# Scaling W1 on VectorE instead of GpSimd

### What is the reference?

```python
h = jnp.einsum('bdc,cid->bci', x, W1) + b1[None]          # I = 128
h = (h - m1[None]) * (g1[None] * jax.lax.rsqrt(v1 + EPS)[None]) + be1[None]
h = jax.nn.relu(h)
y = jnp.einsum('bci,cdi->bcd', h, W2) + b2[None]
y = (y - m2[None]) * (g2[None] * jax.lax.rsqrt(v2 + EPS)[None]) + be2[None]
w = jax.nn.sigmoid(jnp.transpose(y, (0, 2, 1)))
```

### Which lines change?

The W1 lots, all but the first four of the second half, are scaled by VectorE. VectorE scales a lot just before it adds a group's product: one lot ahead of the prep that needs it. GpSimd keeps the packing, the scaling of W2 and those four W1 lots. W1 lots have a semaphore of their own, w1_scaled.

```diff
             pool.wait_ge(bn1_ready, 1)
-            scale1(0, 0, 0)
             for half in range(HALVES):
-                first = LEAD[half] // LOT
                 for j in range(CHUNKS):
                     for g in range(GROUPS):
-                        if j == 0 and g % LOT == 0 and first + g // LOT < LOTS:
-                            scale1(half, 0, first + g // LOT)
                         pack(half, j, 0, g)
                     for g in range(GROUPS):
-                        if g % LOT == 0:
-                            if j < LAST_J:
-                                scale1(half, j + 1, g // LOT)
-                            else:
-                                scale2(half, 0, g // LOT)
+                        if g % LOT == 0 and j == LAST_J:
+                            scale2(half, 0, g // LOT)
                         pack(half, j, LAST_T, g)
...
+            def scale1(half, j, q):
+                use = (LOTS // RAW) * (CHUNKS * 2 * half) + q // RAW + 1
+                dve.wait_ge(raw_loaded[q % RAW], (16 * LOTS // RAW) * j + 16 * use)
+                r = raw[q % RAW][:, :, :]
+                scales = s1t[:, q * LOT * GC:(q + 1) * LOT * GC]
+                nc.vector.tensor_tensor(r, r, scales.unsqueeze(2).to_broadcast([P, LOT * GC, P]),
+                                        ALU.mult).then_inc(w1_scaled, 1)
+
+            def scale_next(half, j, t, g):
+
+                if t == 0 and g == LAST_G:
+                    scale1(half, j + 1, 0)
+                if t == LAST_T and g % LOT == 0 and g // LOT + 1 < LOTS:
+                    scale1(half, j + 1, g // LOT + 1)
...
             dve.wait_ge(bn1_ready, 2)
+            scale1(0, 0, 0)
             dve.sem_inc(group_taken, MM_BANKS)
...
             for half in range(HALVES):
                 for t in range(TILES):
                     for g in range(GROUPS):
+                        first = LEAD[half] // LOT + g // LOT
+                        if t == 0 and g % LOT == 0 and first < LOTS:
+                            scale1(half, 0, first)
+                        scale_next(half, 0, t, g)
                         add_group(half, 0, t, g, shift1_of(g))
                         if half == 0 and t == LAST_T:
                             layer2_step(g)
                 with dve.Fori(1, LAST_J) as j:
                     for t in range(TILES):
                         for g in range(GROUPS):
+                            scale_next(half, j, t, g)
                             add_group(half, j, t, g, so_far(t, g))
```

More of the change, by code:

```diff
@@ L109, in squeeze_expand_gate_kernel @@
         raw_scaled = sem("raw_scaled")
+        w1_scaled = sem("w1_scaled")
         x_packed = sem("x_packed")
@@ L153, in lots, with lead_lots, scaled1, scaled2 @@
             return LOTS * j + (N_ITEMS // LOT * (2 * half + phase) + q + 1)
+        def lead_lots(half):
+            return LEAD[half] // LOT if half > 0 else 0
+        def scaled1(half, j, q):
+            return LOTS * j + CHUNKS * LOTS * half - lead_lots(half) + q + 1
+        def scaled2(half, k, q):
+            return LOTS * k + CHUNKS * LOTS * half + sum(lead_lots(n) for n in range(half + 1)) + q + 1
         def spreads(half, j, g):
@@ L249, in pack @@
                                       ).then_inc(x_packed, 1)
-            def scale1(half, j, q):
-                scale_lot(half, 0, j, q, s1t[:, q * LOT * GC:(q + 1) * LOT * GC])
             def scale2(half, k, q):
@@ L258, in scale2 @@
                           [:, q * LOT * GC:(q + 1) * LOT * GC])
-            pool.wait_ge(bn1_ready, 1)
-            scale1(0, 0, 0)
             for half in range(HALVES):
-                first = LEAD[half] // LOT
                 for j in range(CHUNKS):
                     for g in range(GROUPS):
-                        if j == 0 and g % LOT == 0 and first + g // LOT < LOTS:
-                            scale1(half, 0, first + g // LOT)
                         pack(half, j, 0, g)
                     for g in range(GROUPS):
-                        if g % LOT == 0:
-                            if j < LAST_J:
-                                scale1(half, j + 1, g // LOT)
-                            else:
-                                scale2(half, 0, g // LOT)
+                        if g % LOT == 0 and j == LAST_J:
+                            scale2(half, 0, g // LOT)
                         pack(half, j, LAST_T, g)
@@ L279, in _ @@
                 if half < HALVES - 1:
-                    for q in range(LEAD[half + 1] // LOT):
-                        scale1(half + 1, 0, q)
+                    for q in range(lead_lots(half + 1)):
+                        scale_lot(half + 1, 0, 0, q, s1t[:, q * LOT * GC:(q + 1) * LOT * GC])
         @block.tensor
@@ L297, in prep @@
                 if g % LOT == 0:
-                    pe.wait_ge(raw_scaled, lots(half, phase, j, g // LOT))
+                    q = g // LOT
+                    if phase == 1:
+                        pe.wait_ge(raw_scaled, scaled2(half, j, q))
+                    elif type(j) is int and j == 0 and q < lead_lots(half):
+                        pe.wait_ge(raw_scaled, scaled2(half - 1, CHUNKS, q))
+                    else:
+                        pe.wait_ge(w1_scaled, scaled1(half, j, q))
                 if type(j) is not int or items(half, phase, j, g) > len(banks):
```

### What did one profiled run look like?

How to read it: one execution, slowest core, us unless ns; L and a number is a source line. 1 busy time by engine, 2 the same in 40 slices (tenths; PEclk the granted TensorE clock), 3 DMA queues, 4 the chain that set the end, 5 groups by cost and what they waited for, 6 DMA issues and landing times.

```text
span 804.5 us, 17051 instructions
## 1 busy us (share of the span) xinstructions
PE 735.6 (91%) x6404; PEld 718.5 (89%) x6404; DVE 456.6 (57%) x684; ACT 455.9 (57%) x678; POOL 509.9 (63%) x390
## 2 busy tenths in 40 slices
PE   1979899999999999999959999999999998999993
PEld 0978799999999989999959989999999997999993
DVE  1227943443567777777624434344356775777772
ACT  1435445555777657575735554555677764565652
POOL 2879789899897060606048988989989615061300
PEclk9989999999999999999979999999999998999997
DMA  9688557856733598989994889785673367898677
GB/s 317 203 251 314 228 142 261 282 182 231 249 102 110 170 310 302 318 305 317 397 383 167 287 323 329 262 293 186 233 232 106 105 189 226 311 305 307 229 320 308
DMA packets 153611, 202.98 MB, mean 252 GB/s; under 512 B 4496, under 2 KB 137168, under 8 KB 137168
## 3 DMA queue, kind: packets, MB, share of 16 engines
q1 hardware_dynamic: 144096, 134.95, 52.6%
q10 hardware_dynamic: 9456, 67.21, 21.1%
HBM read 135.04 MB, written 67.11 MB: 251 GB/s over the span
## 4 chain that ended last, share of the span: by engine, by line
PE 56%; POOL 22%; DMA 12%; issue 6%; DVE 2%; SPq 1%; POOLq 0%; ACT 0%; DVEq 0%
PE bank L343 20%; PE bank L329 17%; DMA raw<-L_rec_W 12%; POOL raw L238 11%; POOL packed L247 11%; PE bank L291 9%; PE bank L302 7%; PE bank L312 2%; DVE t2p L659 1%; SPq L195 0%; SPq L168 0%; DVE h L562 0%; DVE spread L653 0%; POOLq L54 0%; DVE spread L652 0%
## 5 line engine op out<-in xcount | busy, mean ns | idle before, releaser
L247 POOL COPY packed<-slot 128x512 f32<-128x512 f32 x256 | 273.5, 1092 | 28.0 <-PE bank L291 28.0
L329 PE MATMUL bank<-turned,wt 128*128 128x128 f32 x2048 | 275.3, 278 | 2.5 <-DVE h L562 2.5
L329 PEld LDWEIGHTS bank<-turned,wt 128*128 128x128 f32 x2048 | 253.2, 195 | 3.5 <-issue 2.7
L434 ACT ACTIVATE wt<-bank 128x512 f32<-128x512 f32 x256 | 152.1, 597 | 175.4 <-PE bank L302 170.4
L343 PE MATMUL bank<-wt,h 128*128 128x128 f32 x2048 | 248.7, 277 | 0.0
L343 PEld LDWEIGHTS bank<-wt,h 128*128 128x128 f32 x2048 | 239.4, 193 | 1.7
L238 POOL TENSOR_TENSOR raw<-raw,s2t 128x1024 f32<-128x1024 f32 x64 | 121.0, 1900 | 164.5 <-DMA raw<-L_rec_W 164.5
L562 DVE TENSOR_TENSOR h<-bank,h 128x512 f32<-128x512 f32 x192 | 132.7, 692 | 159.9 <-PE bank L329 159.9
L429 ACT ACTIVATE turned<-bank 128x512 f32<-128x512 f32 x256 | 152.3, 595 | 104.4 <-PE bank L291 103.8
L592 DVE TENSOR_TENSOR slot<-bank,spread 128x512 f32<-128x512 f32 x224 | 154.9, 692 | 66.4 <-PE bank L343 66.2
L291 PE MATMUL bank<-ident,packed 128*128 128x128 f32 x1024 | 160.0, 280 | 28.9 <-POOL packed L247 26.2
(11 more groups left out here) (44 smaller groups left out, 51.6 us busy)
## 6 DMA issues: line engine op xcount, KB each, us to landing
slot<-r_x SPq DMA_DIRECT2D x64, 1024.0 KB, 8.1
raw<-L_rec_W SPq DMA_DIRECT2D x128, 512.0 KB, 6.6
out<-slot ACTq DMA_DIRECT2D x56, 1024.0 KB, 7.5
out<-spread ACTq DMA_DIRECT2D x8, 1024.0 KB, 7.2
spread<-L_rec_b SPq DMA_DIRECT2D x4, 32.0 KB, 5.8
spread<-L_rec_g SPq DMA_DIRECT2D x4, 32.0 KB, 5.5
spread<-L_rec_be SPq DMA_DIRECT2D x4, 32.0 KB, 4.7
spread<-L_rec_m SPq DMA_DIRECT2D x4, 32.0 KB, 4.5
```

The lines of the kernel that those rows point to most:

```text
L247: nc.gpsimd.tensor_copy(packed_of(half, j, t, g)[:, :, :], x_tile(half, t)[:, :, g * GC:(g + 1) * GC].rearrange("p d c -> p c d")).then_in ...
L329: mm = nc.tensor.matmul(mm_bank[g % MM_BANKS][:, c * P:(c + 1) * P], wt_c[:, g * GC + c, :], turned[g % 2][:, c, :], start=True, stop=True)
L434: nc.scalar.activation(wt[:, g * BANK:(g + 1) * BANK], banks[g % len(banks)][:, :], ACT.Copy).then_inc(prep_copied, 1)
```

### What were the times without the change?

| | before |
|---|---|
| time, median of 3 | 803.53 us |
| the profiled execution: time | 806.35 us |
| the profiled execution: span of the core | 804.5 us |
| TensorE matmuls busy | 735.6 us (91%) |
| VectorE busy | 456.6 us (57%) |
| ScalarE busy | 455.9 us (57%) |
| GpSimd busy | 509.9 us (63%) |
| mean granted TensorE clock | 0.977 |

### What was expected?

GpSimd was taken to set TensorE's pace in tile 1 of the squeeze phase. Gains of 4 us (first chunk), 7.5 us (five later chunks) and 3 us (start of second half) make 14.5 us: 789 us, range 779 to 801.

### Did it help?

The edit saved 4.2% of the run time.

The changed kernel takes 771.58 us (median of 4 runs, 768.8 to 772.6), against 803.02 us for the kernel before (4 runs). The ratio is 0.9584, with a 95% interval of 0.9538 to 0.963: 31.4 us faster, where 14.5 us were forecast. That is outside the range, on the fast side.

The account below looks back on a forecast made before the run.

Parts of the forecast that it names:

- the first chunk: Squeeze phase, first chunk: 17 us of matmuls lacking in its first two stretches, of which only 4 us were counted as gain.
- the five later chunks in which W1 is prepared: The other five chunks with a successor: about 1.5 us gained in each, 7.5 us together.
- the start of the second half: Start of the second half, where packing waited behind a lot: 3 us gained.
- the last expand phase: Expand phase: forecast to be unchanged.
- GpSimd sets the pace in tile 1: Tile 1, squeeze phase: a pair of groups costs GpSimd 4.09 us against TensorE's 3.65; after the change GpSimd needs 2.2 us.
- the loads of the last lots remain: First chunk: most of the 17 us won't come back, partly because the last lots' loads remain; 4 us counted.
- VectorE during the second batch norm: At 60 to 100 us VectorE is already busy 33.67 of 40 us; some seven scalings add 10 us, making it the bottleneck.
- The two engines shut each other out: VectorE's scalings and GpSimd's packs block each other from memory, and late VectorE delays PSUM-freeing adds: 809 us; chance of slower 0.11.

### Why was the prediction wrong?

The direction and the place were right, the size was not. 14.5 us were forecast and 31.4 us came (803.02 to 771.58 us). The step that failed is the pricing of the forecast's sum: each of its three terms came out at more than twice its figure. By the times at which VectorE adds the first group of each chunk, in two profiled executions that differ by 34.9 us, the first chunk gave 10.5 us where 4 were forecast, the five later chunks in which W1 is prepared 15.7 where 7.5 were, and the start of the second half 7.3 where 3 were. The last 1.4 us came in the last expand phase, which was forecast to stay as it was; no run shows why.

**The main cause.** GpSimd's single queue fed TensorE, and it was both overfull and blocked by late data. With VectorE's multiplies left out, so that they don't disturb GpSimd, the kernel takes 766.1 us; with copies on GpSimd that cost what its multiplies cost, 789.8 us; with the waits for the lots as well, 802.2 us, the time of the kernel before. So about two thirds of what the change removes is work (23.7 us) and one third is waiting (12.4 us). The division is known to some 7 us: between the profiled executions it is 19.5 and 13.7 us, and the copies don't stand exactly where the multiplies stood. VectorE's multiplies take part of that back, 5.5 us by the medians and 1.8 us between the profiled executions, which isn't clear of the noise.

**"GpSimd sets the pace in tile 1": right, priced too low.** In tile 1 of a chunk the W1 lots of the next chunk are prepared, one lot to a pair of groups. The forecast set 4.09 us of GpSimd against 3.65 us of TensorE for such a pair, and then allowed 1.5 us a chunk without working it out, 7.5 us for the five later chunks. Its own two figures make 0.44 us a pair, 3.5 us for the eight pairs of a chunk and 17.6 us for five; the five gave 15.7 us by the two traces. TensorE's own figure was taken from a stretch that GpSimd already slowed: 351 matmuls in 40 us, where the same stretch after the change holds 362. The pair takes 3.90 us of GpSimd before the change, and 3.54 us after it, by the starts of GpSimd's packs (117.23 - 113.69):

```profile
113.69 2.95 POOL L260 COPY packed<-slot 128x512 f32<-128x512 f32 x2 [0.41 <-PE bank L293]
117.23 2.92 POOL L260 COPY packed<-slot 128x512 f32<-128x512 f32 x2 [0.59 <-PE bank L293]
120.76 1.88 POOL L260 COPY packed<-slot 128x512 f32<-128x512 f32 x1 [0.62 <-PE bank L293]
```

Eight pairs times 0.36 us are 2.9 us a chunk, of which the groups packed ahead cover a part; where nothing else interfered, 2.1 to 2.5 us came. The first of these chunks gave 4.0 us, probably because it also made up for VectorE's backlog from the first chunk. The first chunk of the second half gave 5.0 us, of which 1.5 us came in its tile 0, where GpSimd was rid of four more lots; why its tile 1 gave 3.5 us stays open.

**Most of the first chunk's loss was held not to come back, as "the loads of the last lots remain": the step that failed there.** 4 us were forecast and 10.5 us came. Of these, 3.8 us stood already at VectorE's first add. Before the change the first pack stood behind the second lot and its multiply, after the change only behind x. GpSimd's first packs before, and below them after:

```profile
19.88 2.04 POOL L247 COPY packed<-slot 128x512 f32<-128x512 f32 x2
```

```profile
16.12 7.13 POOL L260 COPY packed<-slot 128x512 f32<-128x512 f32 x6 [14.65 <-DMA slot<-r_x]
```

The loads of the last lots did remain, but they were asked for earlier. SyncE issues loads in order, and the sixth lot waits for a buffer until TensorE has prepared the second one. Before the change that preparation stood behind GpSimd, and SyncE went on at 28.47 us; the last two lots were asked for at 36.73 and 41.87 us. SyncE's timeline before (start, duration, queue, line, what is loaded):

```profile
5.00 23.43 SPq L178 DMA_DIRECT2D raw<-L_rec_W  x5
28.47 0.58 SPq L168 DMA_DIRECT2D slot<-r_x  x1
...
36.73 0.59 SPq L178 DMA_DIRECT2D raw<-L_rec_W  x1
...
41.87 0.58 SPq L178 DMA_DIRECT2D raw<-L_rec_W  x1
```

And after:

```profile
5.07 18.63 SPq L191 DMA_DIRECT2D raw<-L_rec_W  x5
23.74 0.58 SPq L181 DMA_DIRECT2D slot<-r_x  x1
...
31.80 0.58 SPq L191 DMA_DIRECT2D raw<-L_rec_W  x1
...
36.89 0.58 SPq L191 DMA_DIRECT2D raw<-L_rec_W  x1
```

Everything behind that wait came 4.7 to 5 us sooner, though nothing in SyncE's program was changed. A wait on data was taken for a fixed arrival time; it was the end of a loop through the slow engine. With only GpSimd's waits for the lots put back, SyncE is 2.1 to 2.8 us later again at these three places, and 8.7 of the 10.5 us are gone by the end of the chunk. How much of the gain the earlier loads make by themselves no run shows.

The change also cost something in tile 0 of the first chunk. VectorE scales there the very lot that TensorE prepares next, and not one lot ahead as elsewhere; a pair took 3.90 us from add to add, against 3.53 before and 3.53 with VectorE's multiplies left out.

**VectorE during the second batch norm: it does bind there, at a lower price.** VectorE works out the second batch norm in tile 1 of the first chunk. The forecast held that some seven multiplies would add 10 us there and make it the bottleneck. VectorE is then almost without a gap (0.7 us idle), and TensorE waits for it 1.39 us for a scaled lot and 2.75 us for an add. But from its first add to the first of the next chunk, that tile takes 34.9 us after the change and took 37.6 us before. With VectorE's multiplies left out it takes 32.2 us, and with copies on GpSimd for its old multiplies on top 37.7 us. So the six multiplies that fall in the tile cost 2.8 us there, and the load on GpSimd had cost 5.5 us. The multiplies fit because VectorE had 5.7 us of idle time in this tile before, and because the batch norm's own instructions shrank from 22.2 to 16.4 us in sum; the copies that end it took 7.08 us before, 5.57 after, and 7.87 with the copies on GpSimd. A lot costs VectorE 1.23 us undisturbed, not the estimated 1.4. The Trainium skill, in "VectorE: DVE Perf Modes", section "The TRN2 errata", gives (N+151)/0.96 ns for a float32 tensor_tensor add, measured there at N = 512 and 2048; an estimate by that page for N = 1024 is 1224 ns. The trace's median for the multiply, 1226 ns, agrees.

**The start of the second half: 3 us forecast, 7.3 us came.** Before, GpSimd had to scale the fifth lot before it could pack the first group; that lot's load was issued behind x and came in only at 414.29 us, and TensorE idled 9.60 us. After the change GpSimd packs as soon as x is there. GpSimd's timeline before:

```profile
414.29 1.90 POOL L238 TENSOR_TENSOR raw<-raw,s1t 128x1024 f32<-128x1024 f32 x1 [32.25 <-DMA raw<-L_rec_W]
416.13 2.04 POOL L247 COPY packed<-slot 128x512 f32<-128x512 f32 x2
```

and after the change:

```profile
391.35 6.11 POOL L260 COPY packed<-slot 128x512 f32<-128x512 f32 x6 [25.71 <-DMA slot<-r_x]
```

The kernel as a whole was 16.6 us ahead at that point, so the pack came 416.13 - 391.35 - 16.6 = 8.2 us earlier than its surroundings, and TensorE's idle time fell to 1.41 us. With the waits put back on top of the work, in the kernels without VectorE's multiplies, 7.1 us of this came back at that point. The longest wait for a packed group, 9.6 us, was among the rows the forecast quoted, and so was the wait before it: 32.25 of the 45.6 us for which GpSimd stood waiting for W1 lots are this single one. The forecast gave it 3 us with no reason for the rest.

**"The two engines shut each other out": true, and off the path.** This was the way in which the kernel was to end slower. The mean pack rose from 1092 to 1252 ns, but two of them, 2.5 us, still fit into TensorE's 3.54 us for a pair; GpSimd waited 70.9 us for TensorE. Where GpSimd was full, it was not harmless: with VectorE multiplying and GpSimd doing somewhat more than its old amount of work the kernel took 846.8 us.

### What carries over to other kernels?

An engine that is 63% busy over the span can still set the pace in one stage: count its queue per repeated unit there (here 3.90 us against 3.54 us a pair), and take the other engine's limit from a stretch where it waits for nobody. In an in-order queue, a wait for late data also holds back everything behind it that has its data already, so feeding the bottleneck and work on late data belong in different queues. And a load's arrival is not fixed as long as its issue waits for a buffer that the slow engine has to release.

### What did the runs show of the hardware?

VectorE's multiply of two operands in SBUF and GpSimd's copy hardly overlap. In the changed kernel a pack of 1.09 us takes about 1.9 us when a multiply of 1.23 us has begun, and a multiply takes up to 2.03 us when a pack has:

```profile
39.11 1.22 DVE L579 TENSOR_TENSOR raw<-raw,s1t 128x1024 f32<-128x1024 f32 x1
39.41 1.87 POOL L260 COPY packed<-slot 128x512 f32<-128x512 f32 x1 [0.68 <-PE bank L293]
```

With the multiplies left out, packs are back at 1087 ns on average. VectorE's adds, which read one operand from PSUM, kept 690 ns beside the same packs. The Trainium skill, in "SBUF — State Buffer", section "Who interferes with whom", says that a VectorE instruction with two SBUF inputs contends with a GpSimd instruction that reads SBUF, and that the order of issue decides who blocks. These numbers agree.

A stall of TensorE also cost clock. After the 9.60 us of idling at the start of the second half before the change, its next groups ran at the lower of its two levels (1.2 GHz): eight matmuls took 1.91 us instead of 1.06, and the granted clock of the stretch from 400 to 420 us was 0.81. TensorE's timeline of the kernel before:

```profile
417.31 1.09 PE L291 MATMUL bank<-ident,packed 128*128 128x128 f32 x4 [9.60 <-POOL packed L247]
418.19 1.91 PE L343 MATMUL bank<-wt,h 128*128 128x128 f32 x8
419.90 1.06 PE L291 MATMUL bank<-ident,packed 128*128 128x128 f32 x4
420.75 1.91 PE L329 MATMUL bank<-turned,wt 128*128 128x128 f32 x8
422.46 0.72 PE L291 MATMUL bank<-ident,packed 128*128 128x128 f32 x4
423.01 1.06 PE L329 MATMUL bank<-turned,wt 128*128 128x128 f32 x8
```

After the change the second half starts between 380 and 400 us, and the granted clock is 1.00 there and from 400 to 420 us. From 20 to 60 us it is 1.00 as well, where it was 0.91.
